# SiLU on ScalarE in place of tanh and a VectorE product, with v placed by DMA and a new order of the queues

## The edit

ScalarE's SiLU replaces tanh, the doubling trick in the gate weights and VectorE's gate product. v is computed in plain layout by two products, copied to `v_s`, and 16 DMAs a sequence place it in the windows. The biases of q, k and v enter through a column of ones in place of the mean-free input's last column. The inverse root takes seven steps where it had nine, the row maxima are split for two banks at once, and a few filler steps go. The lists of all engines are put in a new order; ScalarE's is shown whole, the others (TensorE, VectorE, GpSimd) are left out, as are small edits that follow from these.

```diff
-    A_SCALE = float(HD) ** -0.5
+    A_SCALE = float(HD) ** -0.5 / ROOT_LIFT ** 2
...
-        v_win = sb("v_win", [P, V_RING, NW, HP, 2, VW])
+        v_s = sb("v_s", [P, TILES, D])
+        v_win = sb("v_win", [P, V_RING, NW, 2, VW, HP])
...
+            def place_v(T):
+
+                T.wait(done["v_evac"], LAG_A1)
+                T.wait(done["pv"], LAG_A1 + V_RING, 2 * TILES)
+                q = T.seq(LAG_A1)
+                if q == 0:
+                    sp.wait_ge(zeroed, 2)
+                for e in range(2):
+                    rows = v_win[WIN * e:WIN * e + WIN, q % V_RING, :, e, 0:HD, :].rearrange("p w d h -> p w (d h)")
+                    for j in range(NJ):
+                        own = v_s[QD * j:QD * j + QD, :, e * D // 2:e * D // 2 + D // 2]
+                        sp.dma_start(rows[QD:, j::NJ], own).then_inc(done["v_placed"], 16)
+                        n = TILES if j + 1 < NJ else TILES - 1
+                        sp.dma_start(rows[0:QD, j + 1::NJ], own[:, 0:n]).then_inc(done["v_placed"], 16)
...
-                if T.on(LAG_A1): load_x(T)
-                if T1.on(LAG_F[1]): store(T1)
+                if TE.on(LAG_A1): load_x(TE)
+                if T.on(LAG_A1): place_v(T)
+                if T2.on(LAG_F[1]): store(T2)
...
-            def tanh(T, c, i):
+            def silu(T, c, i):
                 T.wait(done[f"f_gate_{c}"], LAG_F[c], TILES, i + 1)
-                T.wait(done[f"f_g_{c}"], LAG_F[c] + 1, TILES, i + 1)
-                act.activation(f_tanh[:, c, i], ps_g[:, 0:FF], ACT.Tanh).then_inc(done[f"f_tanh_{c}"], 1)
+                T.wait(done[f"f_h_{c}"], LAG_F[c] + 1, TILES, i + 1)
+                act.activation(f_g[:, c, i], ps_g[:, 0:FF], ACT.Silu).then_inc(done[f"f_g_{c}"], 1)
...
-                copy(a_xt[:, QD:], ps_m[:, 0:L]).then_inc(done["a_xt"], 1)
+                copy(a_xt[0:D - 1, QD:], ps_m[0:D - 1, 0:L]).then_inc(done["a_xt"], 1)
...
             def v_evac(T):
 
                 T.wait(done["v_ps"], LAG_A1)
-                T.wait(done["pv"], LAG_A1 + V_RING, 2 * TILES)
-                for j in range(2):
-                    q = slice(WIN * j, WIN * j + WIN)
-                    z = copy(v_win[q, T.seq(LAG_A1) % V_RING, :, :, j, 0:HD], ps_m[q, :].rearrange("p (w h d) -> p w h d", w=NW, h=HP))
-                z.then_inc(done["v_evac"], 1)
+                if T.seq(LAG_A1):
+                    act.wait_ge(done["v_placed"], V_PARTS * T.seq(LAG_A1))
+                copy(v_s[:].rearrange("p i d -> p (i d)"), ps_m[:, 0:L]).then_inc(done["v_evac"], 1)
...
-                if T1.on(LAG_A2): k_stacked(T1)
-                if T2.on(LAG_B): b_p_transposed(T2)
-                if T2.on(LAG_A2): o_transposed(T2)
                 if T2.on(LAG_A1): weights_lift(T2)
-                if T2.on(LAG_A1): b_product_evac(T2)
                 if T1.on(LAG_A1): a_normed(T1)
-                if T2.on(LAG_F[0]): h_t(T2, 0, 0)
                 if T2.on(LAG_F[1]): h_lift(T2, 1)
                 if T2.on(LAG_A1): v_evac(T2)
+                if T1.on(LAG_A1): a_x_transposed(T1)
+                if T1.on(LAG_F[0]): f_normed(T1, 0)
                 if T2.on(LAG_F[0]): h_t(T2, 0, 1)
-                if T1.on(LAG_F[0]): f_normed(T1, 0)
-                if T1.on(LAG_A1): a_x_transposed(T1)
                 if T1.on(LAG_A2): exp(T1, 0, 0)
+                if T.on(LAG_A1): weights_evac(T)
                 if T1.on(LAG_A2): exp(T1, 0, 1)
+                if T1.on(LAG_F[0]): x_lift(T1, 0)
+                if T1.on(LAG_A2): probs_t_evac(T1, 0, 0)
+                if T1.on(LAG_A1): squares(T1)
                 if T2.on(LAG_F[1]): h_t(T2, 1, 0)
-                if T1.on(LAG_F[0]): x_lift(T1, 0)
+                if T1.on(LAG_F[1]): f_normed(T1, 1)
+                if T1.on(LAG_A2): probs_t_evac(T1, 0, 1)
+                if T1.on(LAG_F[0]): x_t(T1, 0)
+                if T1.on(LAG_B): b_normed(T1)
+                if T2.on(LAG_A1): b_product_evac(T2)
+                if T1.on(LAG_F[0]): silu(T1, 0, 0)
+                if T1.on(LAG_F[1]): x_lift(T1, 1)
+                if T2.on(LAG_A1): gate_up_evac(T2, 0)
+                if T2.on(LAG_F[1]): h_t(T2, 1, 1)
                 if T1.on(LAG_A1): b_weights_evac(T1)
-                if T1.on(LAG_A1): squares(T1)
-                if T1.on(LAG_F[1]): f_normed(T1, 1)
-                if T1.on(LAG_A2): probs_t_evac(T1, 0, 0)
-                if TE.on(LAG_A1): weights_evac(TE)
-                if T1.on(LAG_F[0]): x_t(T1, 0)
-                if T2.on(LAG_F[1]): h_t(T2, 1, 1)
-                if T1.on(LAG_A2): probs_t_evac(T1, 0, 1)
-                if T1.on(LAG_F[0]): tanh(T1, 0, 0)
-                if T1.on(LAG_B): b_normed(T1)
-                if T1.on(LAG_F[1]): x_lift(T1, 1)
-                if T1.on(LAG_F[0]): tanh(T1, 0, 1)
-                if T2.on(LAG_A1): gate_up_evac(T2, 0)
+                if T1.on(LAG_B): b_x_transposed(T1)
+                if T1.on(LAG_F[0]): silu(T1, 0, 1)
                 if T1.on(LAG_A2): exp(T1, 1, 0)
-                if T1.on(LAG_B): b_x_transposed(T1)
+                if T1.on(LAG_F[1]): x_t(T1, 1)
                 if T1.on(LAG_A2): exp(T1, 1, 1)
-                if T1.on(LAG_F[1]): x_t(T1, 1)
+                if T1.on(LAG_B): b_tv_evac(T1)
                 if T1.on(LAG_A2): probs_t_evac(T1, 1, 0)
-                if T1.on(LAG_B): b_tv_evac(T1)
-                if T1.on(LAG_F[1]): tanh(T1, 1, 0)
+                if T1.on(LAG_F[1]): silu(T1, 1, 0)
                 if T2.on(LAG_A1): gate_up_evac(T2, 1)
                 if T1.on(LAG_F[0]): h_lift(T1, 0)
                 if T1.on(LAG_A2): probs_t_evac(T1, 1, 1)
-                if T1.on(LAG_F[1]): tanh(T1, 1, 1)
+                if T1.on(LAG_F[1]): silu(T1, 1, 1)
+                if T1.on(LAG_B): b_exp(T1)
+                if T.on(LAG_A2): k_stacked(T)
+                if T.on(LAG_A2): q_transposed(T)
+                if T1.on(LAG_B): b_p_transposed(T1)
+                if T1.on(LAG_F[0]): h_t(T1, 0, 0)
                 if T2.on(LAG_A1): down_evac(T2)
-                if T1.on(LAG_B): b_exp(T1)
-                if T.on(LAG_A2): q_transposed(T)
+                if T1.on(LAG_A2): o_transposed(T1)
...
+            def weights_centred(T):
+
+                if T.seq(LAG_A1):
+                    return
+                dve.wait_ge(w_loads, N_W)
+                for i in range(3):
+                    z = dve.tensor_scalar(w_z[:, i, 0:D - 1], w_raw[:, i, 0:D - 1], w_raw[:, i, D - 1:D], None, ALU.subtract)
+                z.then_inc(w_centred, 1)
...
-            def smax_part1(T, i, b):
-
-                T.wait(done["s_shift"], LAG_A2 + 1, 2 * TILES, 2 * i + b + 1)
-                T.wait(done["mx"], LAG_A2, 2 * TILES, 2 * i + b + 1)
-                dve.tensor_copy(mx1[:, i, b * 8:b * 8 + 8], mx[:, i, b * 8:b * 8 + 8]).then_inc(done["mx1"], 1)
-
-            def smax_part2(T, i, b):
-                T.wait(done["mx1"], LAG_A2, 2 * TILES, 2 * i + b + 1)
-                dve.tensor_tensor(mx2[:, i, b * 8:b * 8 + 8], mx[:, i, b * 8:b * 8 + 8], mx1[:, i, b * 8:b * 8 + 8],
-                                  ALU.subtract).then_inc(done["mx2"], 1)
+            def smax_part1(T, i):
+
+                T.wait(done["s_shift"], LAG_A2 + 1, 2 * TILES, 2 * i + 2)
+                T.wait(done["mx"], LAG_A2, 2 * TILES, 2 * i + 2)
+                dve.tensor_copy(mx1[:, i], mx[:, i]).then_inc(done["mx1"], 1)
+
+            def smax_part2(T, i):
+                T.wait(done["mx1"], LAG_A2, TILES, i + 1)
+                dve.tensor_tensor(mx2[:, i], mx[:, i], mx1[:, i], ALU.subtract).then_inc(done["mx2"], 1)
...
-            def newton_a(T, j):
+            def root_a(T, j):
                 a1_step(T, f"y{j}")
                 if j == 0:
                     T.wait(done["qk_n"], LAG_A1 + 1)
                 dve.tensor_tensor(rs_a[:], rs_y[:, j], rs_y[:, j], ALU.mult).then_inc(done["a1_vec"], 1)
 
-            def newton_b(T, j):
+            def root_b(T, j):
                 a1_step(T, f"a{j}")
-                dve.scalar_tensor_tensor(rs_b[:], rs_a[:], -0.5, ms_x[:], ALU.mult, ALU.mult).then_inc(done["a1_vec"], 1)
-
-            def newton_y(T, j):
-                a1_step(T, f"b{j}")
-                dve.scalar_tensor_tensor(rs_y[:, j + 1], rs_b[:], 1.5, rs_y[:, j], ALU.add, ALU.mult
+                dve.scalar_tensor_tensor(rs_b[:], rs_a[:], (1.0, -0.5 / ROOT_LIFT ** 2)[j], ms_x[:], ALU.mult, ALU.mult
+                                         ).then_inc(done["a1_vec"], 1)
+
+            def root_c(T):
+                a1_step(T, "b0")
+                dve.scalar_tensor_tensor(rs_c[:], rs_b[:], -10.0 / 3.0, rs_b[:], ALU.add, ALU.mult
+                                         ).then_inc(done["a1_vec"], 1)
+
+            def root_y(T, j):
+                a1_step(T, ("c0", "b1")[j])
+                dve.scalar_tensor_tensor(rs_y[:, j + 1], (rs_c, rs_b)[j][:], (5.0, 1.5)[j], rs_y[:, j], ALU.add, ALU.mult
                                          ).then_inc(done["a1_vec"], 1)
...
```

(239 more changed lines are left out.)

39 lines of the change are left out of this document (11 added, 28 removed).

## What the kernel has to compute

```
x = x + attn_a(layernorm(x))   # 16 heads of 8, q and k normed by RMS, causal window of 32
x = x + ffn(layernorm(x))      # FP4 quantise and dequantise of every operand, blocks of 16
x = x + attn_b(layernorm(x))   # one head of 128, causal
x = x + ffn(layernorm(x))      # same weights as the first

def ffn(x):                    # fp4 stands for quantise and dequantise
    gate, y = fp4(x) @ fp4(w_gate).T, fp4(x) @ fp4(w_up).T      # 128 -> 352
    h = silu(gate) * y
    return fp4(h) @ fp4(w_down).T                               # 352 -> 128
```

## The kernel as it stood

| what | before |
|---|---|
| device time, median of 3 (range) | 979.91 us (976.89 to 981.96) |
| profiled execution, its own time | 976.28 us |
| its span | 974.5 us |
| PE busy | 850.4 us (87%) |
| DVE busy | 815.4 us (84%) |
| ACT busy | 666.2 us (68%) |
| POOL busy | 499.2 us (51%) |
| mean granted TensorE clock | 0.950 |

### Profiler output for the unedited kernel

How to read it: one execution, slowest core, us unless ns; L and a number is a source line. 1 busy time by engine, 2 the same in 40 slices (tenths; PEclk the granted TensorE clock), 3 DMA queues, 4 the chain that set the end, 5 groups by cost and what they waited for, 6 DMA issues and landing times.

```text
span 974.5 us, 33128 instructions
## 1 busy us (share of the span) xinstructions
PE 850.4 (87%) x12145; PEld 599.5 (62%) x12145; DVE 815.4 (84%) x2875; ACT 666.2 (68%) x1516; POOL 499.2 (51%) x890
## 2 busy tenths in 40 slices
PE   2778999899999999999999999999899999987754
PEld 1445666666666666666666766666666666665542
DVE  6566799898999989998999989999889999988632
ACT  1556577777787777777777777777777777775431
POOL 3233356555555646655555545665555555655321
PEclk9889899999999999999999999999999999999765
DMA  2000000000000000000000000000000000000000
GB/s 79 2 7 2 2 12 13 3 13 13 14 13 13 13 13 12 4 13 13 13 14 12 13 13 13 3 13 13 12 13 14 12 13 13 5 4 7 7 6 11
DMA packets 20386, 11.79 MB, mean 12 GB/s; under 512 B 1600, under 2 KB 20224, under 8 KB 20224
## 3 DMA queue, kind: packets, MB, share of 16 engines
q1 hardware_dynamic: 19648, 9.40, 3.4%
q10 hardware_dynamic: 576, 0.26, 0.1%
HBM read 5.46 MB, written 4.19 MB: 10 GB/s over the span
## 4 chain that ended last, share of the span: by engine, by line
PE 49%; issue 16%; POOL 13%; DVE 8%; ACT 1%; POOLq 0%; DVEq 0%; ACTq 0%
PE ps_m L1077 10%; PE ps_s L1077 7%; PE ps_g L1077 7%; PE ps_u L1077 5%; PE ps_a L1077 4%; PE ps_x L1077 4%; PE ps_pt L1179 4%; POOL f_rstd L387 3%; PE ps_x L1237 3%; PE ps_u L1230 2%; POOL f_nb L389 2%; POOL f_hq L428 2%; POOL f_xq L412 2%; POOL f_xs L403 2%; DVE y_in L962 1%
## 5 line engine op out<-in xcount | busy, mean ns | idle before, releaser
L428 POOL TENSOR_TENSOR f_hq<-f_hr,h_short 128x352 f32<-128x352 f32 x128 | 101.7, 814 | 98.0 <-DVE f_hr L722 98.0
L420 POOL TENSOR_TENSOR f_hs<-f_h,h_inv 128x704 f32<-128x704 f32 x64 | 88.7, 1386 | 118.8 <-DVE h_inv L894 118.8
L1077 PE MATMUL ps_x<-wd_t,f_ht 128*128 128x128 f32 x768 | 120.2, 297 | 6.7 <-ACT f_ht L471 6.3
L1077 PEld LDWEIGHTS ps_x<-wd_t,f_ht 128*128 128x128 f32 x768 | 107.2, 207 | 23.7 <-ACT f_ht L471 17.4
L811 DVE TENSOR_REDUCE mx<-ps_s 128x8 f32<-128x512 f32 x128 | 87.9, 687 | 25.7 <-PE ps_s L1077 24.8
L1077 PE MATMUL ps_g<-wgu_t,f_xt 128*128 128x352 f32 x256 | 100.2, 474 | 1.3 <-DVE f_g L920 0.5
L1077 PE MATMUL ps_u<-wgu_t,f_xt 128*128 128x352 f32 x256 | 99.9, 472 | 0.6 <-issue 0.6
L537 ACT ACTIVATE f_hlift<-f_hs 128x704 bf16<-128x704 f32 x64 | 50.6, 791 | 71.1 <-POOL f_hs L420 71.1
L471 ACT ACTIVATE f_ht<-ps_x 128x384 f32<-128x384 f32 x128 | 62.9, 491 | 46.3 <-PE ps_x L1237 45.5
L1237 PE MATMUL ps_x<-ident,f_hq 128*128 128x128 f32 x384 | 68.5, 290 | 18.5 <-POOL f_hq L428 15.3
L471 ACT ACTIVATE v_win<-ps_m 64x512 f32<-64x512 f32 x64 | 40.5, 632 | 63.8 <-PE ps_m L1077 63.4
(11 more groups left out here) (173 smaller groups left out, 2270.5 us busy)
## 6 DMA issues: line engine op xcount, KB each, us to landing
x_ln<-in_L_attn_a_x_dram SPq DMA_DIRECT2D x32, 128.0 KB, 2.3
out_dram<-y_out SPq DMA_DIRECT2D x32, 128.0 KB, 1.8
ffn_raw<-in_L_ffn_w_down_dram SPq DMA_DIRECT2D x1, 176.0 KB, 4.4
ffn_raw<-in_L_ffn_w_gate_dram SPq DMA_DIRECT2D x2, 64.0 KB, 4.8
ffn_raw<-in_L_ffn_w_up_dram SPq DMA_DIRECT2D x2, 64.0 KB, 4.4
w_raw<-in_L_attn_a_wq_w_dram ACTq DMA_DIRECT2D x1, 64.0 KB, 2.2
w_raw<-in_L_attn_a_wk_w_dram ACTq DMA_DIRECT2D x1, 64.0 KB, 2.9
bias<-in_L_attn_a_wq_b_dram SPq DMA_DIRECT2D x1, 64.0 KB, 3.7
```

What stands on the lines that cost most here:

```text
L420: pool.tensor_tensor(f_hs[:, c].rearrange("p (b k) -> p b k", k=FP4_BLOCK), f_h[:, c].rearrange("p i (b k) -> p (i b) k", k=FP4_BLOCK), h_ ...
L428: pool.tensor_tensor(f_hq[:, c, i, 0:FF].rearrange("p (b k) -> p b k", k=FP4_BLOCK), f_hr[:, c, i * FF:i * FF + FF].rearrange("p (b k) -> ...
L1077: return pe.matmul(out, lhsT, rhs, start=start, stop=stop, skip_group_check=True)
```

## On the chip

Slower: a run takes 15.4% more time than it did.

The changed kernel took 1129.7 us (median of 4 runs, 1121.43 to 1134.94), the kernel before 978.4 us beside it: a ratio of 1.1539, 95% interval 1.1452 to 1.1625. The profiled execution took 1121.43 us, with a span of 1119.6 us and a mean granted clock of 0.902.

The account below looks back on a forecast made before the run. ScalarE was to bound the turn: 20.60 + 5.13 - 0.63 = 25.1 us, 26.9 at 93% filling, plus 0.2 for emptied pipelines, 27.1; about 987 us in all. Predicted 985 us, 8 chances in 10 between 930 and 1055.

Parts of the forecast that it names:

- Placing v by DMA: Placing v in its windows moves to DMA, has most of a turn before its reader, and was kept off the path.
- The work of ScalarE and VectorE: Per turn, ScalarE was to rise from 20.60 to 25.1 us and VectorE to fall from 24.77 to about 22.
- that of TensorE: TensorE's work per turn was to fall by 1.3 us, from 25.14 to 23.8 us.
- 64 new products of v: On TensorE, 64 products of 128 columns at 302 ns were to add about 19.3 us in all.
- 32 small products: On TensorE, the old small products for v were to go, saving 36.4 us in all.
- Four table loads a turn: On ScalarE, switching between exp and SiLU was to cost four loads of 1,283 ns, 5.1 us a turn.
- 0.2 us a turn for a pipeline that empties around each load: Estimated extra on ScalarE around table loads, lifting the turn from 26.9 to 27.1 us.
- ScalarE was to be the longest engine: ScalarE, at 25.1 us a turn, was to become the longest engine, with the turn 93% filled at 26.9 us.
- the way to the faster side: Lighter TensorE and VectorE let ScalarE run nearly without gaps: 25.6 us a turn, about 933 us; faster by over 0.5%: 0.38.
- 985 us forecast: Predicted time of the whole changed kernel, with 8 chances in 10 between 930 and 1055 us.

## Afterwards

### Why the prediction was wrong

The main cause of the 15% is the output store held up in SyncE's queue behind the DMAs that place v. With the store put one place earlier in SyncE's list and nothing else changed, the kernel took 981.23 us in place of 1129.7, level with the kernel before (ratio 1.002, interval 0.9982 to 1.0057); with the list left alone and four output buffers in place of two it took 982.64 us. Both edits leave the 16 DMAs of v and the table loads as they are, and neither shares a line with the other.

- **Placing v by DMA was held to be off the path, since v has most of a turn before its reader. This is the step that failed.** It is true of v: in the changed kernel TensorE's list of waits from 100 to 900 us has none for the placed v. But the 16 DMAs share an in-order queue with the output store, and that was not looked at. SyncE first waits for the eviction of v, 21 us in a turn on average (253.0 us in 12 turns), then issues 16 DMAs, most at 0.64 us each, 10.7 us in all, and then the store, which lands 2.07 us after. The output has two buffers, and the one in question had been full since 564.80 us when its store went out at 619.23.
- **What it cost.** VectorE waited 3.5 us for the store each time, TensorE waited for VectorE, and the turn closed to a loop: 13.2 us from v's eviction (608.15 us) to the output step (621.39), 20.4 us from there to the next eviction of v (641.80), together the 33.65 us of a turn. Nothing that an engine saves shortens the first part.
- **The clock added to it in most turns.** In the 4.2 us stop TensorE was busy for 0.48 us, and the next 5.2 us ran at a granted clock of 0.50. The way from the output step to the next eviction of v then took 20.4 us, where with the store put earlier, at a clock of 1.00, it took 18.2. Not every stop did this: the turn from 525.99 to 556.73 us kept a clock of 1.00 and took 30.74 us. So the wait alone made some 3 us of a turn (30.74 against 27.59), and the clock what lies above that, up to 35.61 us at 0.81 in the longest turn.
- **The work of ScalarE and VectorE was about right, that of TensorE was not.** ScalarE was put at 25.1 us a turn and had 24.63; VectorE at 22 and had 22.53. TensorE was to fall from 25.14 to 23.8 and had, once the store was early and the clock full, 25.20: its turn did not get lighter. One term of its sum was too small: the 64 new products of v were counted at one record each, 19.3 us, and are 128 records that took 25.8 us in the changed kernel. (The row that the price came from has 22.2 us for 64 such products, and the "32 small products" taken away per sequence are likewise 16 of two records.) Another change was not in the sum: the products that read the placed v took 50.5 us in place of 43.1. Both together are some 0.4 us a turn of the 1.4 missing; the rest was not followed.
- **Four table loads a turn came as forecast, and did not set the time.** Without them, Tanh standing for Silu and its product with the sigmoid left out, the changed kernel still took 1120.53 us; with the store early as well it took 954.86 us, so that the loads cost 26.4 us of the 160 us that they last. The "0.2 us a turn for a pipeline that empties around each load" is not seen: a load starts at 624.39 us, 0.02 us after the activation before it, lasts 1.28 us, and the next activation starts at 625.69. The Trainium skill, page "ScalarE: Activation LUTs", section "What ACT_TABLE_LOAD costs", gives the same 1,283 ns and about 1,380 ns of drain on top; the drain does not show here, and the measurement decides.
- **ScalarE was to be the longest engine, and was not.** With the store early a turn took 27.59 us, with TensorE busy for 25.20 of it and ScalarE for 24.08; without the loads as well it took 27.09. So the way to the faster side, ScalarE nearly without gaps at 25.6 us a turn, was not reached, and neither turn came under the 26.90 us of the kernel before. (That the kernel without loads is still the faster one, at 954.86 us, comes mostly from its start and end: its first output step is at 128.45 us in place of 137.94.) That 981.23 us with the store early lies next to the 985 us forecast is luck: the forecast came to it by ScalarE as the longest engine, and leaving out ScalarE's loads shortened this turn by only 0.50 us. What bounds the turn once the store is early and the loads are gone was not tried.

So the engines' sums compared the work of a turn, and they had no row for the queue that issues DMAs. The wait to look for was in the text of the change: a list of SyncE with a step that waits for the middle of a turn, and behind it a step whose buffer has only two turns of slack.

### What to carry to other kernels

A DMA queue is an engine with a list of its own: when DMAs are added to it, count their issue time (16 DMAs, 10.7 us here) and ask of every DMA that stands behind them what it now waits for and who waits for its buffer. Put first what is ready first, or give the late one a deeper ring: either gave back 147 us or more of the 151 us lost. Before a table load is blamed or excused, measure it in the kernel in which it will run: the same 125 loads cost 103 us in the kernel before, 26 us in the changed one with the store early, and about 9 us, no more than the spread of the runs, where the held-up store set the pace.

### What was not expected of the hardware

A DMA of 8 or 16 KB in pieces of 256 bytes, from SBUF to SBUF, held SyncE's queue for 0.60 us; a store of 128 KB to HBM held it for 0.38 us in the kernel before and for 0.58 right behind these DMAs. The bytes did not set the time to issue. A stop of 4.2 us, with TensorE busy for 0.48 us in it, was followed by 5.2 us at half the clock in which TensorE had no gap, so that a wait of 3.8 us cost about 6 us in that turn (33.65 us against 27.59 with the store early). After a stop much like it, with TensorE busy for 0.86 us in the 4.0 us before 557.00 us, the clock stayed at 1.00 for the 11 us behind it.
